# Last layer norm moved into the convolution phase; spectral products stored at one step and turned without a copy

## The chip, the cores and the metric

The kernel runs on the eight cores of one Trainium2 chip. The phases that the change touches work on the core's own 4 of the 32 samples (earlier ones run over all 32 on every core, for a normalisation over the whole batch), and no core waits for another. The metric is device time in microseconds of the slowest core. In the profile's words PE is TensorE's matmul, PEld its weight load, DVE is VectorE, ACT is ScalarE, POOL is GpSimd and SP is SyncE, which here only issues DMAs.

## What is computed

The reference is a stack of four mixed layers on an image batch of 32 x 32 x 32 x 64. The change touches the last step of all, a spectral (STU) layer on the tokens `t` (32 samples, 1024 tokens, 64 channels), and the layer norm ahead of it:

```python
def _ln_t(v, eps=1e-05):
    m = jnp.mean(v, axis=-1, keepdims=True)
    s = jnp.var(v, axis=-1, keepdims=True)
    return (v - m) / jnp.sqrt(s + eps)
...
t = t + _L3_attn_ref(_ln_t(t), L3_attn_qkv_w, L3_attn_qkv_b, L3_attn_out_w, L3_attn_out_b)
t = t + _L3_ffn_ref(_ln_t(t), L3_ffn_sigma, L3_ffn_phi, L3_ffn_M_u, L3_ffn_M_phi_plus, L3_ffn_M_phi_minus, ...)
...
# inside _L3_ffn_ref: causal convolution with 16 filters and their sign-alternated twins
U_plus = jnp.fft.irfft(Vf[None, :, :, None] * Uf_p[:, :, None, :], n=n, axis=1)[:, :sl]
out = jnp.einsum('btkd,k,kde->bte', U_plus, s, Mpp) + jnp.einsum('btkd,k,kde->bte', U_minus, s, Mpm)
```

## The kernel before

The program is a row of phases, and each phase is a block: all engines meet at its end, the phase's semaphores are cleared, and only then does the next phase start. The last three phases matter here.

**Causal attention** (`causal_attention_phase`, from L1887). The core's four samples run as a software pipeline; the order of the work on each engine is written out by hand in tables of step numbers. When a sample is done, VectorE's `finish` adds the residual into `t5[:, m]` (L2500) and makes the norm for the last layer: sums (L2400), negative means (L2405), centring into the tile `cen1` (L2410); ScalarE squares (L2321); VectorE sums the squares (L2415) and forms the variance (L2420); GpSimd raises it to the power -0.5 (`rstd`, L2031) and multiplies (`next_input`, L2036), which writes `u[:, m]`. For samples 0 to 2 this lies among the next sample's attention. For sample 3 nothing is left beside it.

**Convolution** (`convolution_phase`, from L2594). TensorE transforms each sample's `u` to spectra (`transform`, L2687): 16 matmul instructions per sample, half in each of two halves h of 4 blocks of 128 tokens, with `u` as stationary and the cosine and sine table `w_dft` as moving operand. PSUM has two sets of buffers for this (`g_prod` and `g_made`), so sample b waits until sample b - 2 has been taken. VectorE takes half 0 and ScalarE half 1 of each sample, each with three instructions (`take_spectra`: L2719, L2720 and a negation, L2745 on VectorE, L2731 on ScalarE) into `w_spec`, laid out as partition, frequency (128), a (2, the copy and its turned twin), sample (4), block (8). When all is taken, TensorE makes filters (`make`, L2656) and multiplies them with the spectra (`multiply`, L2673). ScalarE writes each finished product of 512 columns back (`write`, L2726) into the view `product`, that is, into both a of every even frequency of `w_spec`, which is no longer needed by then.

**Synthesis** (`synthesis_phase`, from L2755). SyncE loads two constants, `i_ident` and `i_basis` (L2785). ScalarE and GpSimd copy the products into a dense tile `i_staged` (`stage`, L2830, four instructions of 128 x 512 each, one per sample and half). TensorE turns each block of 128 x 128 with a transpose (L2803: the product is the stationary operand, the identity moves), ScalarE and VectorE take the result to `i_z` (L2826), TensorE goes back to tokens (L2813), VectorE masks and adds the residual (L2849, L2852), and SyncE stores (L2788). TensorE's order is turn(0), turn(1), invert(0), turn(2), invert(1), turn(3), invert(2), invert(3).

Semaphores carry all order between engines; within an engine instructions start in the order written.

## Time and profile before

| | us |
|---|---|
| time, median of 3 runs (lowest, highest) | 1789.06 (1788.41, 1792.53) |
| the profiled execution's own time | 1807.24 |
| its span on the slowest core, core 4 | 1805.4 |
| spans of the eight cores | 1783.4 to 1805.4 |
| PE busy, of that span | 1669.9 (92%) |
| DVE busy | 1084.7 (60%) |
| ACT busy | 1058.0 (59%) |
| POOL busy | 486.7 (27%) |

The span runs from the first to the last instruction of a core; 1.8 us lie around it. The profiled execution is 18 us longer than the median of the unprofiled ones, on a core that is longer than six of the other seven by over 13 us; the tail that is changed has the same order of events on all cores. A granted clock of 1.00 is 2.4 GHz on TensorE, 0.50 is 1.2 GHz.

### The profile page before, as it was taken

Reading aid. Unit: us, or ns where it says so; the run is one execution under the profiler, and the core shown is the slowest. Engines: PE = TensorE matmul, PEld = TensorE weight load, DVE = VectorE, ACT = ScalarE, POOL = GpSimd, SP = SyncE. Lnnn points to the kernel's source line nnn. Section 1 sums busy time; section 2 is a strip of 40 time slices with the busy share of each in tenths; the row PEclk is TensorE's granted clock in tenths of the full one; section 3 lists DMA queues with packets and bytes.
Section 4 is the critical chain, followed back from the end, with each engine's and each line's share of the span. In section 5 each row is a group of like instructions: output and inputs, shape, how many; then the busy total and the mean of one; then the engine's idle time right before and its main releaser. Section 6 shows DMA issues by size and latency. Waiting matters only on the chain. (4 is left out here: it accounts for less than half of the span.)

```text
span 1805.4 us, 43952 instructions; the slowest of 8 cores (1783.4 to 1805.4 us)
## 1 busy us (share of the span) xinstructions
PE 1669.9 (92%) x19058; PEld 963.2 (53%) x19058; DVE 1084.7 (60%) x2370; ACT 1058.0 (59%) x1469; POOL 486.7 (27%) x392
## 2 busy tenths in 40 slices
PE   4999999999999849999999999999977788997998
PEld 2666666666666623443343333333357334546996
DVE  4666767777777544666666666665443676723332
ACT  2444555555555419778888888888823245572332
POOL 0033344334433532333323333333240000010000
PEclk8788999999999969999999999999975678996999
DMA  7322333433340010110111110000010622100001
GB/s 197 85 63 63 83 69 71 105 69 69 66 104 25 19 29 20 44 42 24 42 36 36 53 36 24 19 13 12 1 31 4 110 50 46 22 2 2 4 4 30
DMA packets 76973, 82.31 MB, mean 46 GB/s; under 512 B 54748, under 2 KB 57436, under 8 KB 75740
## 3 DMA queue, kind: packets, MB, share of 16 engines
q1 hardware_dynamic: 76776, 79.44, 18.8%
q8 instruction: 153, 2.51, 0.6%
q14 instruction: 44, 0.36, 0.1%
HBM read 65.69 MB, written 13.73 MB: 44 GB/s over the span
## 5 line engine op out<-in xcount | busy, mean ns | idle before, releaser
L1294 ACT ACTIVATE b_e<-b_scores,b_k 128x1024 f32<-128x1024 f32 x256 | 270.8, 1108 | 91.6 <-PE b_scores L1218 90.4
L1218 PE MATMUL b_scores<-b_qa,b_ka 64*128 64x512 f32 x1024 | 255.9, 618 | 2.3 <-DVE b_k L1375 2.3
L1303 ACT ACTIVATE b_e<-b_e 128x2048 f32<-128x2048 f32 x128 | 244.9, 1913 | 8.7 <-issue 1.1
L1225 PE MATMUL b_attn<-b_e,b_xn 128*64 128x512 f32 x1024 | 247.9, 605 | 1.5 <-ACT b_e L1303 1.5
L1225 PEld LDWEIGHTS b_attn<-b_e,b_xn 128*64 128x64 f32 x1024 | 62.1, 136 | 172.0 <-issue 127.1
L1218 PEld LDWEIGHTS b_scores<-b_qa,b_ka 64*128 64x128 f32 x1024 | 88.6, 187 | 110.1 <-issue 100.9
L1094 POOL TENSOR_TENSOR b_st<-b_st,b_minus_half 128x8 f32<-128x8 f32 x64 | 105.0, 1641 | 154.4 <-DVE b_st L1344 154.4
L1089 POOL TENSOR_TENSOR b_sqr<-b_cen 128x512 f32<-128x512 f32 x64 | 66.5, 1039 | 275.2 <-DVE b_cen L1338 275.2
L2454 DVE TENSOR_REDUCE c_top<-c_rows 128x1 f32<-128x512 f32 (+3 forms) x192 | 102.1, 555 | 50.7 <-PE c_rows L2117 31.9
L2352 ACT ACTIVATE shared<-c_keys 128x512 f32<-128x512 f32 (+3 forms) x192 | 89.7, 491 | 68.6 <-PE c_keys L2136 43.2
L263 POOL TENSOR_TENSOR a_st<-a_st,a_minus_half 128x2 f32<-128x2 f32 x32 | 22.5, 703 | 330.4 <-DVE a_st L777 249.2
L326 PE MATMUL a_ps<-a_image,a_mixed_w 128*64 128x512 f32 x384 | 96.9, 638 | 4.9 <-DVE a_mixed_w L736 4.8
L2114 PE MATMUL c_rows<-c_ks,c_qs 96*128 96x512 bf16 (+3 forms) x192 | 74.5, 393 | 10.7 <-DVE c_top L2454 5.7
L595 ACT COPY a_ft<-a_ps 64x512 f32<-64x512 f32 x64 | 37.0, 578 | 74.9 <-PE a_ps L404 74.1
L606 ACT ACTIVATE a_big<-a_ps,a_b 128x512 f32<-128x512 f32 x64 | 44.0, 688 | 58.6 <-PE a_ps L435 58.6
L1351 DVE TENSOR_TENSOR b_xn<-b_cen,b_st 128x512 f32<-128x512 f32 (+1 forms) x64 | 66.9, 1045 | 16.2 <-POOL b_st L1094 16.2
L2031 POOL TENSOR_TENSOR c_st<-c_st,c_minus_half 128x8 f32<-128x8 f32 x8 | 13.1, 1638 | 233.6 <-DVE c_st L2420 233.6
L2133 PE MATMUL c_keys<-c_qs,c_ks 99*128 99x512 bf16 (+3 forms) x192 | 63.9, 342 | 9.1 <-DMA c_ks<-bounce_scratch 5.3
L2710 ACT COPY g_filt<-g_made 128x512 f32<-128x512 f32 x56 | 32.9, 588 | 65.9 <-PE g_made L2656 65.9
L815 DVE COPY a_ft<-a_ps 64x512 f32<-64x512 f32 x64 | 44.4, 693 | 43.7 <-PE a_ps L404 42.8
L270 POOL TENSOR_TENSOR a_ln<-a_ln,a_minus_half 128x8 f32<-128x8 f32 x30 | 49.3, 1643 | 77.1 <-DVE a_ln L835 77.1
L435 PE MATMUL a_ps<-a_xt,a_w 64*128 64x512 f32 x256 | 66.2, 634 | 3.1 <-DVE a_big L826 0.9
(384 smaller groups left out, 3550.3 us busy)
## 6 DMA issues: line engine op xcount, KB each, us to landing
a_image<-xp_dram SPq DMA_DIRECT2D x64, 289.0 KB, 8.1
a_xs<-xc_dram SPq DMA_DIRECT2D x16, 512.0 KB, 6.4
a_xr<-x_dram SPq DMA_DIRECT2D x32, 256.0 KB, 9.3
x_scratch<-a_x SPq DMA_DIRECT2D x32, 256.0 KB, 2.7
n_x2in<-x_scratch SPq DMA_DIRECT2D x32, 256.0 KB, 2.7
b_m_in<-stu_m_dram SPq DMA_DIRECT2D x16, 512.0 KB, 4.5
bounce_scratch<-c_parts SPq DMA_DIRECT2D x8, 384.0 KB, 4.2
c_qs<-bounce_scratch SPq DMA_DIRECT2D x24, 128.0 KB, 5.0
```

The lines of the kernel that those rows point to most:

```text
L326: pe.matmul(ps1[yp * C:(yp + 1) * C, s, 0:512], mixed_w[:, e, s * COLUMNS + t * C:s * COLUMNS + (t + 1) * C], image[:, 2 * e + s, yp:yp + ...
L435: m = pe.matmul(ps0[:, s, half * 512:(half + 1) * 512], w0[rows, hh * P:(hh + 1) * P], xt[rows, 2 * e + s, 0:512], start=True, stop=True)
L1089: pool.tensor_tensor(sqr[k].ap(), cen[k].ap(), cen[k].ap(), ALU.mult).then_inc(S[f"sqr{k}"], 1)
L1094: pool.tensor_tensor(st[k][:, 2], st[k][:, 3], minus_half.ap(), ALU.pow).then_inc(S[f"rstd{k}"], 1)
L1218: t = pe.matmul(scores[:, kb % 2, h * HT:(h + 1) * HT], ka[rows, m % 2, kb * P:(kb + 1) * P], qa[rows, m % 2, :], start=True, stop=True)
L1225: t = pe.matmul(attn[h * C:(h + 1) * C, m % 2, :], xn[:, m % 3, token_block(kb), :], e2[:, kb % 4, h * HT:(h + 1) * HT], start=(kb == 0), ...
L1294: act.activation(e1[:, kb % 4], scores[:, kb % 2], ACT.Exp, bias=k2[:, m % 2, kb * 32:kb * 32 + 1]).then_inc(S["e1"], 1)
L1303: act.activation(e2[:, pair], e1[:, pair], ACT.Exp).then_inc(S["e2"], 2)
L1351: dve.tensor_tensor(out, cen[k][:, :, from_channel:C], per_tile(st[k][:, 2], C - from_channel), ALU.mult)\
L2114: t = pe.matmul(rows_ps[:, n % 2, 0:hi - lo], qs[0:R, slot, h, qb * P:(qb + 1) * P], ks[0:R, slot, h, lo:hi], start=True, stop=not diagonal)
L2352: act.activation(p[:, (g % 2) * H + h, 0:hi - lo], keys_ps[:, n % 2, 0:hi - lo], ACT.Exp).then_inc(S["e"], 1)
L2454: dve.tensor_reduce(top[:, lo // 512, h * KB + qb:h * KB + qb + 1], rows_ps[:, n % 2, 0:hi - lo], X, ALU.max, negate=True)\
```

## The change

1. In the causal phase the last sample's `finish` becomes `residual` alone; ScalarE's last `square` and GpSimd's last `rstd` and `next_input` go.
2. The convolution phase does this norm itself, ahead of the spectra on VectorE and ScalarE, with the rest on GpSimd, and writes in place into `u[:, 3]`. TensorE waits for it (`last_u`) only before the transform of the last sample.
3. SyncE loads the inverse table in the convolution phase instead of the synthesis; the identity is the one that an earlier phase loaded.
4. The products are written into a = 0 of every frequency instead of both a of every even one. Real and imaginary part thus lie at one uniform step of 64 elements (256 bytes), so a block of 128 of them is one operand; the transposes read it in `w_spec`, and `stage` with its tile goes. The rows come out in another order, for which the inverse table is permuted on the host.

```diff
--- before.py
+++ after.py
@@ -2053,8 +2053,6 @@
                     rstd(1, m - 1)
                     next_input(m - 1, *at(j, half, -1))
             samples(body)
-            rstd(1, OWN - 1)
-            next_input(OWN - 1, HB - 1, 1)
 
         @block.tensor
         def _(pe):
@@ -2386,7 +2384,6 @@
                     exponential(OWN - 1, g, h)
             for i in range(2):
                 take_output(OWN - 1, i)
-            square(1, OWN - 1)
 
         @block.vector
         def _(dve):
@@ -2499,14 +2496,6 @@
                     dve.wait_ge(S["u_ready"], m)
                 dve.tensor_tensor(t5[:, m], t5[:, m], work[:, 0:512].rearrange("p (n c) -> p n c", c=C), ALU.add)\
                     .then_inc(S["t5"], 1)
-
-            def finish(m, j, half):
-                residual(m, j, half)
-                sums(1, m, t5[:, m])
-                means(1)
-                centre(1, t5[:, m])
-                sum_squares(1, m)
-                variance(1)
 
             for m in range(2):
                 stage_y(m, 0, m)
@@ -2588,10 +2577,10 @@
             take_reciprocals(OWN - 1)
             for i in range(2):
                 divide(OWN - 1, i)
-            finish(OWN - 1, HB - 1, 1)
-
-
-def convolution_phase(nc, w, spec, product):
+            residual(OWN - 1, HB - 1, 1)
+
+
+def convolution_phase(nc, d, w, spec, product, inverse):
 
 
 
@@ -2620,7 +2609,10 @@
         filt_top = w.filt_top
         spectra = [[(prod[h].ap().rearrange("p f a b m -> p (f a b m)"), made[0][h].ap())[k].rearrange("p (n f) -> p n f", f=NF)
                     for h in range(2)] for k in range(2)]
-        S = {n: sem(n) for n in "made taken0 taken1 prod written dft0 dft1 spec0 spec1".split()}
+        sqr = ctx.enter_context(nc.sbuf_tensor("g_sqr", [P, NBLK, C], F32))
+        ln = ctx.enter_context(nc.sbuf_tensor("g_ln", [P, 6, NBLK], F32))
+        last, last_u = w.t5[:, OWN - 1], u[:, OWN - 1]
+        S = {n: sem(n) for n in "made taken0 taken1 prod written dft0 dft1 spec0 spec1 half summed mean cen sqr squared var rstd last_u inverse".split()}
         block = ctx.enter_context(nc.Block())
 
         def filters(g, par):
@@ -2632,6 +2624,9 @@
         def made_tile(g, n, par):
             half, eq = shape(g)[2:4]
             return made[n % BANKS][par].ap().rearrange("p (x i f) -> p x i f", x=eq, i=NBLK)
+
+        def by_tile(col):
+            return col.unsqueeze(2).broadcast_to([P, NBLK, C])
 
         def steps(g):
 
@@ -2680,6 +2675,8 @@
 
             def transform(b, h):
 
+                if b == OWN - 1:
+                    pe.wait_ge(S["last_u"], 1)
                 if b >= 2:
                     pe.wait_ge(S[f"spec{h}"], b - 1)
                 for n in range(NBLK // 2):
@@ -2725,11 +2722,27 @@
             eng.wait_ge(S["prod"], h + 1)
             copy(product[:, h * FB // 2:(h + 1) * FB // 2], prod[h % 2].ap()).then_inc(S["written"], 1)
 
+        @block.sync
+        def _(sp):
+            sp.dma_start(inverse.ap(), d["stu_inverse"]).then_inc(S["inverse"], 16)
+            sp.wait_ge(S["inverse"], 16)
+
+        @block.gpsimd
+        def _(pool):
+            pool.memset(ln[:, 5], -0.5).then_inc(S["half"], 1)
+            pool.wait_ge(S["half"], 1)
+            pool.wait_ge(S["var"], 1)
+            pool.tensor_tensor(ln[:, 4], ln[:, 3], ln[:, 5], ALU.pow).then_inc(S["rstd"], 1)
+            pool.wait_ge(S["rstd"], 1)
+            pool.tensor_tensor(last_u, last_u, by_tile(ln[:, 4]), ALU.mult).then_inc(S["last_u"], 1)
+
         @block.scalar
         def _(act):
             def negate(out, src):
                 return act.activation(out, src, ACT.Copy, scale=-1.0)
 
+            act.wait_ge(S["cen"], 1)
+            act.activation(sqr.ap(), last_u, ACT.Square).then_inc(S["sqr"], 1)
             for b in range(OWN):
                 take_spectra(act, act.copy, negate, 1, b)
             for g in range(len(GROUPS)):
@@ -2744,6 +2757,15 @@
             def negate(out, src):
                 return dve.tensor_scalar(out, src, -1.0, None, ALU.mult)
 
+            dve.tensor_reduce(ln[:, 0], last, X, ALU.add).then_inc(S["summed"], 1)
+            dve.wait_ge(S["summed"], 1)
+            dve.tensor_scalar(ln[:, 1], ln[:, 0], -1.0 / C, None, ALU.mult).then_inc(S["mean"], 1)
+            dve.wait_ge(S["mean"], 1)
+            dve.tensor_tensor(last_u, last, by_tile(ln[:, 1]), ALU.add).then_inc(S["cen"], 1)
+            dve.wait_ge(S["sqr"], 1)
+            dve.tensor_reduce(ln[:, 2], sqr.ap(), X, ALU.add).then_inc(S["squared"], 1)
+            dve.wait_ge(S["squared"], 1)
+            dve.tensor_scalar(ln[:, 3], ln[:, 2], 1.0 / C, EPS, ALU.mult, ALU.add).then_inc(S["var"], 1)
             for b in range(OWN):
                 take_spectra(dve, dve.tensor_copy, negate, 0, b)
             for g in range(len(GROUPS)):
@@ -2752,7 +2774,7 @@
                         take_part(dve, dve.tensor_copy, 0, g + 1, q)
 
 
-def synthesis_phase(nc, d, product, active, t5):
+def synthesis_phase(nc, d, product, active, t5, ident, basis):
 
     with ExitStack() as ctx:
         sems = ctx.enter_context(Semaphores(nc))
@@ -2765,15 +2787,11 @@
 
         turned = [[ctx.enter_context(nc.psum_tensor(f"i_turned{k}{h}", [P, NBLK // 2, P], F32)) for h in range(2)] for k in range(2)]
         tokens = [ctx.enter_context(nc.psum_tensor(f"i_tokens{k}", [P, NBLK, C], F32)) for k in range(2)]
-        ident = sb("ident", [P, P])
-        basis = sb("basis", [P, 2, P])
-        staged = sb("staged", [P, OWN, NBLK, NF])
         z = sb("z", [P, 2, NBLK, P])
         masked = sb("masked", [P, OWN, NBLK, C])
         out = sb("out", [P, OWN, NBLK, C])
-        consts = sem("consts")
         stored = sem("stored")
-        S = {n: sem(n) for n in "staged0 staged1 turned0 turned1 z0 z1 tokens masked out".split()}
+        S = {n: sem(n) for n in "turned0 turned1 z0 z1 tokens masked out".split()}
         block = ctx.enter_context(nc.Block())
 
         def sample(name, b):
@@ -2781,8 +2799,6 @@
 
         @block.sync
         def _(sp):
-            for dst, src in ((ident, "ident"), (basis, "stu_inverse")):
-                sp.dma_start(dst.ap(), d[src]).then_inc(consts, 16)
             for b in range(OWN):
                 sp.wait_ge(S["out"], b + 1)
                 sp.dma_start(sample("out", b), out[:, b]).then_inc(stored, 16)
@@ -2790,17 +2806,14 @@
 
         @block.tensor
         def _(pe):
-            pe.wait_ge(consts, 32)
-
             def turn(b):
                 k = b % 2
                 for h in range(2):
-                    pe.wait_ge(S[f"staged{h}"], b + 1)
                     if b >= 2:
 
                         pe.wait_ge(S[f"z{h}"], b - 1)
                     for n in range(NBLK // 2):
-                        t = pe.transpose(turned[k][h][:, n, :], staged[:, b, h * (NBLK // 2) + n, :], ident.ap())
+                        t = pe.transpose(turned[k][h][:, n, :], product[:, :, :, b * NBLK + h * (NBLK // 2) + n].rearrange("p f a -> p (f a)"), ident.ap())
                     t.then_inc(S[f"turned{h}"], 1)
 
             def invert(b):
@@ -2825,22 +2838,10 @@
                 eng.wait_ge(S["tokens"], b - 1)
             copy(z[:, b % 2, h * (NBLK // 2):(h + 1) * (NBLK // 2), :], turned[b % 2][h].ap()).then_inc(S[f"z{h}"], 1)
 
-        def stage(eng, copy, h, b):
-            blocks = slice(b * NBLK + h * (NBLK // 2), b * NBLK + (h + 1) * (NBLK // 2))
-            copy(staged[:, b, h * (NBLK // 2):(h + 1) * (NBLK // 2)].rearrange("p n (a f) -> p n a f", a=2),
-                 product.rearrange("p f a m -> p m a f")[:, blocks]).then_inc(S[f"staged{h}"], 1)
-
         @block.scalar
         def _(act):
             for b in range(OWN):
-                stage(act, act.copy, 0, b)
-            for b in range(OWN):
                 take(act, act.copy, 0, b)
-
-        @block.gpsimd
-        def _(pool):
-            for b in range(OWN):
-                stage(pool, pool.tensor_copy, 1, b)
 
         @block.vector
         def _(dve):
@@ -2858,16 +2859,17 @@
                 finish(b)
 
 
-def spectral_phase(nc, d, w):
+def spectral_phase(nc, d, w, ident):
 
     with ExitStack() as ctx:
         def sb(name, shape, dt=F32):
             return ctx.enter_context(nc.sbuf_tensor("w_" + name, shape, dt))
 
         spec = sb("spec", [P, NF, 2, OWN, NBLK])
-        product = spec.ap().rearrange("p (f r) a b n -> p f r (a b n)", r=2)[:, :, 0].rearrange("p f (a m) -> p f a m", a=2)
-        convolution_phase(nc, w, spec, product)
-        synthesis_phase(nc, d, product, w.active, w.t5)
+        product = spec.ap().rearrange("p (f r) a b n -> p f r a (b n)", r=2)[:, :, :, 0]
+        inverse = sb("inverse", [P, 2, P])
+        convolution_phase(nc, d, w, spec, product, inverse)
+        synthesis_phase(nc, d, product, w.active, w.t5, ident, inverse)
 
 
 def layouts(inputs):
@@ -2998,7 +3000,7 @@
     weight = np.where(freq == 0, 1.0, 2.0)[:, None] / (2 * BLK)
     inv_im = -np.sin(at) * weight
     inv_im[0] = top / (2 * BLK)
-    inverse = np.stack([np.cos(at) * weight, inv_im]).reshape(2, NF // 2, 2, BLK)
+    inverse = np.stack([np.cos(at) * weight, inv_im]).reshape(2, NF // 2, 2, BLK).transpose(1, 0, 2, 3)
     out["stu_inverse"] = inverse.reshape(P, 2, BLK)
     return {n: np.ascontiguousarray(v, dtype=np.float32) for n, v in out.items()}
 
@@ -3026,7 +3028,7 @@
             causal.p = shared.ap().rearrange("p (k n) -> p k n", n=512)
             recurrence_phase(nc, d, wx, gram, states, w, causal, gauss)
             causal_attention_phase(nc, d, states, causal, w)
-        spectral_phase(nc, d, w)
+        spectral_phase(nc, d, w, gauss.ident)
 
 
 def kernel(**inputs):
```

How the engines' rows move, at the places that matter. VectorE, from the last sample's divisions to the first spectra, before:

```order
L2492 TENSOR_TENSOR c_ot<-c_ot,c_work 128x512 x2
L2500 TENSOR_TENSOR n_x2in<-n_x2in,c_work 128x512
L2400 TENSOR_REDUCE c_st<-n_x2in 128x8
L2405 TENSOR_SCALAR c_st<-c_st 128x8
L2410 TENSOR_TENSOR c_cen<-n_x2in,c_st 128x512
L2415 TENSOR_REDUCE c_st<-c_sqr 128x8
L2420 TENSOR_SCALAR c_st<-c_st 128x8
L1920 UNCONDITIONAL_BRANCH
L2742 UNCONDITIONAL_BRANCH
L2719 COPY w_spec<-g_prod 128x128x4
L2720 COPY w_spec<-g_prod 64x128x4
L2745 TENSOR_SCALAR w_spec<-g_prod 64x128x4
```

and VectorE in the changed kernel (the name `n_x2in` is the tile of `t5`, `n_u` that of `u`):

```order
L2489 TENSOR_TENSOR c_ot<-c_ot,c_work 128x512 x2
L2497 TENSOR_TENSOR n_x2in<-n_x2in,c_work 128x512
L1920 UNCONDITIONAL_BRANCH
L2755 UNCONDITIONAL_BRANCH
L2760 TENSOR_REDUCE g_ln<-n_x2in 128x8
L2762 TENSOR_SCALAR g_ln<-g_ln 128x8
L2764 TENSOR_TENSOR n_u<-n_x2in,g_ln 128x512
L2766 TENSOR_REDUCE g_ln<-g_sqr 128x8
L2768 TENSOR_SCALAR g_ln<-g_ln 128x8
L2716 COPY w_spec<-g_prod 128x128x4
L2717 COPY w_spec<-g_prod 64x128x4
L2758 TENSOR_SCALAR w_spec<-g_prod 64x128x4
```

The two branches are the end of one phase and the start of the next: the five norm instructions have gone from one side of it to the other, and stand ahead of the first spectra.

GpSimd, the last rows of the program, before:

```order
L2036 TENSOR_TENSOR n_u<-c_cen,c_st 128x512
L1920 UNCONDITIONAL_BRANCH
L84 ISA x2
L2840 UNCONDITIONAL_BRANCH
L2830 COPY i_staged<-w_spec 128x512 x4
L2757 UNCONDITIONAL_BRANCH
```

and in the changed kernel:

```order
L2036 TENSOR_TENSOR n_u<-c_cen,c_st 128x512
L1920 UNCONDITIONAL_BRANCH
L84 ISA
L2730 UNCONDITIONAL_BRANCH
L2732 MEMSET g_ln 128x8
L2735 TENSOR_TENSOR g_ln<-g_ln 128x8
L2737 TENSOR_TENSOR n_u<-n_u,g_ln 128x512
L2598 UNCONDITIONAL_BRANCH
L84 ISA x2
```

Its last power and product stand inside the convolution phase, behind a small fill; the four staging copies are gone.

SyncE and TensorE at the synthesis. SyncE before, and then in the changed kernel:

```order
L2782 UNCONDITIONAL_BRANCH
L2785 DMA i_ident<-ident_dram 128x128
L2785 DMA i_basis<-stu_inverse_dram 128x256
L2788 DMA out_dram<-i_out 128x8x64 x4
```

```order
L2725 UNCONDITIONAL_BRANCH
L2727 DMA w_inverse<-stu_inverse_dram 128x256
L2598 UNCONDITIONAL_BRANCH
L2800 UNCONDITIONAL_BRANCH
L2804 DMA out_dram<-i_out 128x8x64 x4
```

The load of the inverse table has moved a phase ahead and the identity's is gone, so that only the stores are left in the last phase. TensorE's rows there keep their number and order; only the operand's name changes (before, then after):

```order
L2803 MATMUL i_turned<-i_ident,i_staged 128x128 x16
L2813 MATMUL i_tokens<-i_z,i_basis 128x512 x2
```

```order
L2816 MATMUL i_turned<-n_ident,w_spec 128x128 x16
L2826 MATMUL i_tokens<-i_z,w_inverse 128x512 x2
```

The stationary operand of the transposes is now read where it was stored, at a step of 64 elements.

## Rows read from the trace of the kernel before

**Rows 1.** The page's head and its part 1, engines' busy time over the span.

```profile
span 1805.4 us, 43952 instructions; the slowest of 8 cores (1783.4 to 1805.4 us)
...
PE 1669.9 (92%) x19058; PEld 963.2 (53%) x19058; DVE 1084.7 (60%) x2370; ACT 1058.0 (59%) x1469; POOL 486.7 (27%) x392
```

**Rows 2.** DVE timeline: start us, length us, instruction, xcount, [idle before <-releaser].

```profile
1640.11 0.69 DVE L2500 TENSOR_TENSOR n_x2in<-n_x2in,c_work 128x512 f32<-128x512 f32 x1 [2.62 <-PE c_work L2182]
1640.83 0.69 DVE L2400 TENSOR_REDUCE c_st<-n_x2in 128x8 f32<-128x512 f32 x1
...
1643.87 0.17 DVE L2420 TENSOR_SCALAR c_st<-c_st 128x8 f32<-128x8 f32 x1
1649.96 0.69 DVE L2719 COPY w_spec<-g_prod 128x512 f32<-128x512 f32 x1 [5.92 <-PE g_prod L2687]
...
1652.85 0.69 DVE L2719 COPY w_spec<-g_made 128x512 f32<-128x512 f32 x1 [0.79 <-PE g_made L2687]
...
1658.51 0.68 DVE L2745 TENSOR_SCALAR w_spec<-g_made 64x512 f32<-64x512 f32 x1
```

**Rows 3.** POOL timeline of the same stretch.

```profile
1644.12 1.64 POOL L2031 TENSOR_TENSOR c_st<-c_st,c_minus_half 128x8 f32<-128x8 f32 x1 [23.71 <-DVE c_st L2420]
1645.83 1.04 POOL L2036 TENSOR_TENSOR n_u<-c_cen,c_st 128x512 f32<-128x512 f32 x1
```

**Rows 4.** PE timeline of the same stretch.

```profile
1647.95 3.68 PE L2687 MATMUL g_prod<-w_dft,n_u 128*64 128x128 f32 x32 [7.88 <-PEq L85]
...
1653.50 1.93 PE L2687 MATMUL g_prod<-w_dft,n_u 128*64 128x128 f32 x32
1655.25 1.93 PE L2687 MATMUL g_made<-w_dft,n_u 128*64 128x128 f32 x32
1659.26 2.09 PE L2656 MATMUL g_made<-w_psi,w_mats 64*64 64x64 f32 x128 [2.08 <-DVE w_spec L2745]
```

**Rows 5.** PE timeline of core 2 at the same event.

```profile
1637.22 3.64 PE L2656 MATMUL g_made<-w_psi,w_mats 64*64 64x64 f32 x128 [2.08 <-DVE w_spec L2745]
```

**Rows 6.** Chain that ended last, in order of time: start us, us, what.

```profile
1785.74 2.14 DMA i_basis<-stu_inverse_dram
...
1787.92 3.68 PE i_turned L2803 x16
1791.60 2.02 PE i_tokens L2813 x4
```

**Rows 7.** ACT timeline at the start of the synthesis.

```profile
1784.03 0.59 ACT L2726 COPY w_spec<-g_prod 128x512 f32<-128x512 f32 x1 [6.88 <-PE g_prod L2673]
1785.34 3.97 ACT L2830 COPY i_staged<-w_spec 128x512 f32<-128x512 f32 x4 [0.73 <-PEq L85]
```

**Rows 8.** PEld timeline of the synthesis: weight loads.

```profile
1787.92 3.28 PEld L2803 LDWEIGHTS i_turned<-i_ident,i_staged 128*128 128x128 f32 x16 [4.03 <-DMA i_basis<-stu_inverse_dram]
...
1793.45 0.80 PEld L2803 LDWEIGHTS i_turned<-i_ident,i_staged 128*128 128x128 f32 x7 [0.29 <-issue]
```

**Rows 9.** Stretches of the synthesis: busy us (x instructions), granted clock, DMA share, GB/s.

```profile
1784.00:1785.00 1.00, 0.00 (x0) 0.00 (x0) 0.00 (x0) 0.59 (x1) 0.00 (x0) 1.00 0.00 0
1785.00:1786.00 1.00, 0.00 (x0) 0.00 (x0) 0.00 (x0) 0.66 (x1) 0.65 (x1) 0.62 0.00 0
...
1788.00:1792.00 4.00, 4.00 (x17) 3.73 (x18) 1.06 (x2) 2.38 (x4) 1.40 (x2) 0.50 0.00 0
...
1793.00:1801.00 8.00, 7.51 (x30) 3.93 (x28) 5.80 (x9) 1.17 (x2) 0.00 (x0) 1.00 0.29 66
```

**Rows 10.** PEld timeline at the causal phase's end, at half clock.

```profile
1628.19 3.48 PEld L2159 LDWEIGHTS c_work<-c_pick,c_ot 128*128 128x128 f32 x16 [1.42 <-issue]
```

**Rows 11.** Copies of 128 x 512 by line: ns of one, minimum/median/maximum.

```profile
L2317 ACT COPY n_x2in<-c_t x4: 609/619/651, 1414.3 to 1585.1; 128x512 f32<-128x512 f32 x4
...
L588 ACT COPY a_fs<-a_ps x32: 1018/1040/1086, 59.1 to 624.1; 128x512 f32<-128x512 f32 x32
```

## The prediction, made before the changed kernel ran

> **What bounds the kernel now.** I read the page's head first: the span of the slowest core is 1805.4 us and TensorE is busy for 92% of it [rows 1]. The change adds no matmul and takes none away, so it can only win where TensorE waits. I therefore looked for its idle time in the last three phases and read each engine's timeline there. The first place is the seam between attention and convolution: TensorE sits idle for 7.88 us before its first transform [rows 4]. What fills that time is a chain: VectorE adds the last residual, sums, centres, waits for a square, sums again [rows 2], GpSimd then needs 1.64 and 1.04 us [rows 3], and then all engines meet. After the transforms TensorE waits another 2.08 us for VectorE's last spectra before the filters [rows 4]. The second place is the start of the synthesis, where the chain of waits goes through the load of the inverse table: 2.14 us of DMA, and TensorE starts at 1787.92 [rows 6] although the phase opened at 1785.34 [rows 7]. From there to the end TensorE is the chain. The profiled execution took 1807.24 us against a span of 1805.4, and 18 us more than the median of 1789.06; I take differences from the trace and subtract them from the median.
>
> **The seam, part by part.** Before, the residual ends at 1640.80 and GpSimd's product at 1646.87; TensorE starts at 1647.95, so the meeting costs 1.08 us [rows 2, 3, 4]. In the changed kernel the meeting begins at 1640.80 already, and VectorE and TensorE start at about 1641.88. VectorE then does the same five norm instructions, with ScalarE's square between: before, from 1640.83 to 1644.04, 3.21 us [rows 2]. It is free at 1645.09. Its first input, half a sample of transforms, takes half of 3.68 us even at the low clock [rows 4], so it is there at 1643.7: the 5.92 us that VectorE waited before its first spectra, and the 0.79 us before its second [rows 2], go. Twelve spectra instructions follow: the last nine ran unbroken from 1652.85 to 1659.19, 0.704 us each [rows 2], so twelve take 8.45 us and end at 1653.54 instead of 1659.19. ScalarE has the same number at 0.59 us each (the same shape) [rows 7] and ends earlier. TensorE's filters follow VectorE's last spectra by 0.07 us [rows 2, 4]. **Seam: -5.65 us.**
>
> What hides the rest: GpSimd's power and product start after the variance, at 1645.1, and end at about 1647.9 [rows 3]. TensorE needs them for sample 3, for which it also needs the buffer of sample 1, free when VectorE has taken it, 1645.09 + 6 x 0.704 = 1649.3. That is 1.4 us of slack; if it were gone, each us beyond would delay TensorE and then VectorE. Behind the new wait on TensorE only the transforms of sample 3 are queued, and VectorE and ScalarE wait for them with two samples of work in hand. GpSimd's fill of 128 x 8 stands ahead of a wait of three us. SyncE's load of the inverse table now has the whole convolution, over 120 us, to land.
>
> **The synthesis, part by part.** The two constant loads and the eight staging copies (ScalarE 3.97 us for four [rows 7], GpSimd the same number beside it) are gone. Either one alone would leave the other: without the load the first transpose would still wait for a staged copy, a quarter of 3.97 us. Both gone, TensorE can start when ScalarE did, at 1785.34 instead of 1787.92. **Start: -2.58 us.** The write of the last product stays: 0.59 us of runs of 32 elements, as before [rows 7].
>
> The new price is the step of 64 elements at which the 32 transposes load their stationary operand. No weight load in the trace of before reads single fp32 elements at a step, so I bound it. Contiguous, 16 loads at the low clock took 3.28 us, 0.205 each, and at full clock seven took 0.80, about 0.11 each [rows 8]; the 16 loads of another line took 3.48 us at the low clock, 0.218 each, with matmuls of four columns behind them [rows 10], so such a run is bound by its loads, not by its matmuls. Lower end: the step costs nothing, 0 us. The nearest rows for the other end are copies: contiguous, ScalarE copies 512 columns within SBUF in 0.62 us; with single elements at a step a copy takes 1.04 us [rows 11], and the staging copies, which gather from this very tile, take 0.99 us each [rows 7]. So a stepped element costs at least (1.04 - 0.62) / 512 = 0.82 ns (the extra alone) and at most 1.04 / 512 = 2.03 ns (with the instruction's fixed part spread over it). For 128 elements that is 0.105 to 0.26 us, where a contiguous load has 0.205 at the low and 0.108 at full clock: the lower end again adds nothing, the upper one 16 x 0.055 + 16 x 0.152 = 3.3 us. I take twice the contiguous rate of full clock, 0.218 us at either clock, because the copies show about this factor once a fixed part is allowed for: the first 16 loads go from 0.205 to 0.218 (+0.2), the later 16 from 0.108 to 0.218 (+1.8). Both groups are on the path, because TensorE never waits between 1787.92 and the last tokens. **Step: +2.0 us, ends 0 and 3.3**, and about 9 in a rival below.
>
> The Trainium skill, SBUF — State Buffer, "Door 1: The DMA port swizzle" (its note on cachelines), says that SBUF is read in lines of 16 bytes and that an access pattern needs two hits on a line to run at full rate; by that rule every element of the new operand pays, as it does in the copies of this trace [rows 11], and the sum of seam, start and step is -6.2 us. By the contiguous loads alone [rows 8, 10] it would be -8.2 us. No row of before shows the rule on TensorE itself.
>
> The clock: the granted clock was 1.00 until about a us after TensorE stopped, then 0.50 until about 1792 [rows 9], so the transposes of samples 0 and 1 and part of the first tokens ran at 1.2 GHz. With a gap of 1.3 us instead of 3.9 it may stay at full speed. If loads are bound by their step this gives back only the tokens, 2.02 against 1.72 us, -0.3; if they are not, 16 x 0.1 = 1.6 more. I take -0.3.
>
> **Sum**: -5.65 - 2.58 + 2.0 - 0.3 = -6.5 us. 1789.06 - 6.5 = 1782.6; against the profiled execution, 1800.7.
>
> **The rivals.**
> A, the step is free: weight loads run at the contiguous rate. For it: at full clock a contiguous column already takes 0.108 / 128 = 0.84 ns [rows 8], two cycles of 2.4 GHz, which is no less than the copies' extra of 0.82 ns, so the read may hide. Sum -5.65 - 2.58 = -8.2, and up to -1.9 for the clock: 1779.0 to 1780.9, taken as 1780.
> B, each element costs two accesses: a column takes two cycles, at the low clock too (0.218 us for 128 [rows 10]), and if each cycle were an access of its own, at 1.7 ns, a load takes 0.436 us and 32 take 13.9 instead of 3.28 + 16 x 0.108 = 5.0 us: +8.9. The sum is +0.7 - 0.3, so 1789.5, slower than before by a hair. It decides from (5.65 + 2.58) / 32 = 0.26 us more per load on. Against it: the copies of the same step lose a factor under two, not four. The result would be over 0.3% slower only if a load cost 0.43 us more.
> C, the clock falls in the gap before the filters. After its transforms TensorE waits 2.4 us for VectorE (1651 to 1653.5), and before that it now works in pieces. On core 2 the filter group after the same 2.08 us gap took 3.64 instead of 2.09 us [rows 5, 4]: +1.6. One core of eight did so before. If it becomes the rule, 1784.2.
> D, the change does not do what it says at the seam: VectorE is the bound in both kernels, so if its norm were also delayed by TensorE or ScalarE (the square needs the meeting too), part of 5.65 goes. Each part is a row of before, so I give it little; half of it lost is 1785.4.
>
> **How the numbers follow.** My forecast with the step at 0.218 us: 0.42. A: 0.30. C: 0.12. B: 0.10. D: 0.06. The kernel's runs differ by a few us and a measurement can tell about 0.3%, 5.4 us, from no change. So 1783.7 is the limit: A lies under it surely, my forecast by a little more than 1 us (three times in four), C mostly not: 0.30 + 0.33 + 0.04 = 0.67 faster. Slower by over 0.3% needs a load price beyond B, or a disturbed clock elsewhere: 0.04. The range leaves out B's far end and the best of A: 1778.3 to 1787.5.
>
> **What would show it.** Right at the seam: TensorE's first transform within 1.2 us of the residual's end, VectorE's variance 3.2 us later, its twelve spectra unbroken, and the first filter matmul 12.8 us after the residual's end (before: 18.5). GpSimd's product must end before VectorE takes sample 2. Right at the synthesis: the first transpose about 1.3 us after the start of ScalarE's last write, and no DMA in the chain. The step's price is the weight loads of the transposes at full clock: seven in 0.80 us says A, about 1.5 says my value, about 3 says B. The forecast is wrong if those loads move by more than 0.1 us each from 0.218, if VectorE's spectra have holes, or if the granted clock shows 0.50 in the first filters on most cores.

## The result, and the profile after

The changed kernel took 1783.34 us in the median (1779.93 the lowest), the kernel before 1789.83 beside it (1785.97 the lowest). The ratio is 0.9964 with a 95% interval of 0.9953 to 0.9975: 6.4 us less, between 4.5 and 8.4. That is faster by 0.36%, a little over the 0.3% that can be told from no change. The forecast was 6.5 us. The sum came out; two of its terms did not, and what follows shows that the misses cancelled.

The head and part 1 of the changed kernel's page, against [rows 1]:

```profile
span 1781.9 us, 43943 instructions; the slowest of 8 cores (1770.7 to 1781.9 us)
...
PE 1646.6 (92%) x19058; PEld 949.5 (53%) x19058; DVE 1081.2 (61%) x2370; ACT 1054.4 (59%) x1465; POOL 482.6 (27%) x389
```

TensorE has the same 19058 instructions. ScalarE lost four and GpSimd three net: the staging copies, with a fill gained on GpSimd. The two spans, 1805.4 and 1781.9, must not be subtracted: the profiled execution of before was 18 us over its median. Events inside one core's seam or tail can be.

**The seam.** VectorE of the changed kernel, core 7, against [rows 2] (start us, length us, instruction, what ended the idle time before):

```profile
1621.16 0.69 DVE L2497 TENSOR_TENSOR n_x2in<-n_x2in,c_work 128x512 f32<-128x512 f32 x1 [1.20 <-PE c_work L2180]
1622.90 0.69 DVE L2760 TENSOR_REDUCE g_ln<-n_x2in 128x8 f32<-128x512 f32 x1 [1.05 <-PEq L85]
...
1625.94 0.17 DVE L2768 TENSOR_SCALAR g_ln<-g_ln 128x8 f32<-128x8 f32 x1
1626.02 0.69 DVE L2716 COPY w_spec<-g_prod 128x512 f32<-128x512 f32 x1
...
1633.80 0.68 DVE L2758 TENSOR_SCALAR w_spec<-g_made 64x512 f32<-64x512 f32 x1
```

The residual ends at 1621.85. The meeting of the engines now follows at once and costs 1.05 us, the norm runs beside TensorE, and the copy at 1626.02 follows it with no idle time, where [rows 2] has 5.92 us. TensorE of the same core, against [rows 4]:

```profile
1622.90 3.28 PE L2684 MATMUL g_prod<-w_dft,n_u 128*64 128x128 f32 x32 [1.78 <-PEq L85]
...
1628.16 1.97 PE L2684 MATMUL g_prod<-w_dft,n_u 128*64 128x128 f32 x32 [0.23 <-DVE w_spec L2758]
1630.38 1.97 PE L2684 MATMUL g_made<-w_dft,n_u 128*64 128x128 f32 x32 [0.25 <-DVE w_spec L2758]
1634.53 2.62 PE L2651 MATMUL g_made<-w_psi,w_mats 64*64 64x64 f32 x128 [2.19 <-DVE w_spec L2758]
```

The idle time of 7.88 us has become 1.78. The transform of the last sample, at 1630.38, waits 0.25 us for VectorE and not for GpSimd, whose product is done at 1629.01:

```profile
1626.26 1.64 POOL L2735 TENSOR_TENSOR g_ln<-g_ln 128x8 f32<-128x8 f32 x1 [3.29 <-DVE g_ln L2768]
1627.97 1.04 POOL L2737 TENSOR_TENSOR n_u<-n_u,g_ln 128x512 f32<-128x512 f32 x1
```

**The tail.** The chain that ended last on core 7, against [rows 6]; no DMA stands in it any more:

```profile
1763.81 2.93 PE i_turned L2816 x16
1766.73 2.91 PE i_tokens L2826 x4
1769.64 1.13 PE i_turned L2816 x8
1770.78 1.72 PE i_tokens L2826 x4
```

On core 3 the clock stayed at 1.00 through the gap. Its windows (us; PE, PEld, DVE, ACT, POOL busy; granted clock, DMA share, GB/s), against [rows 9], then its weight loads, against [rows 8]:

```profile
1752.71:1753.71 1.00, 0.00 (x0) 0.00 (x0) 0.00 (x0) 0.59 (x1) 0.00 (x0) 1.00 0.00 0
1753.71:1754.71 1.00, 0.58 (x4) 0.61 (x5) 0.00 (x0) 0.00 (x0) 0.00 (x0) 1.00 0.00 0
1754.71:1755.71 1.00, 1.00 (x9) 1.00 (x9) 0.13 (x1) 0.60 (x1) 0.00 (x0) 1.00 0.00 0
```

```profile
1754.10 2.42 PEld L2816 LDWEIGHTS i_turned<-n_ident,w_spec 128*128 128x128 f32 x16 [1.52 <-issue]
...
1758.27 1.10 PEld L2816 LDWEIGHTS i_turned<-n_ident,w_spec 128*128 128x128 f32 x7 [0.21 <-issue]
```

Sixteen loads take 2.42 us, where before they took 3.28 at half clock. On core 0 the clock fell, first the window in which it did, then the loads:

```profile
1754.30:1755.30 1.00, 0.59 (x3) 0.62 (x4) 0.00 (x0) 0.00 (x0) 0.00 (x0) 0.58 0.00 0
1755.30:1756.30 1.00, 1.00 (x7) 1.00 (x6) 0.00 (x0) 0.42 (x1) 0.00 (x0) 0.50 0.00 0
```

```profile
1754.68 3.32 PEld L2816 LDWEIGHTS i_turned<-n_ident,w_spec 128*128 128x128 f32 x16 [1.52 <-issue]
```

So at 1.2 GHz the step costs 3.32 against 3.28 us for sixteen, next to nothing.

The same intervals on all eight cores, medians, with lowest and highest in brackets. In two rows cores 6 and 7 of before are left out: for the last 20 us of the filters and through the tail their granted clock never rose above 0.81, and their tails took 20.24 and 20.09 us.

| us | before | after |
|---|---|---|
| end of residual to VectorE's last spectra | 18.4 (17.9 to 18.7) | 12.63 (12.63 to 12.83) |
| end of residual to first filter matmul | 18.49 (18.05 to 18.79) | 12.68 (12.68 to 13.25) |
| start of last product write to first weight load of the transposes | 3.9 (3.88 to 4.02) | 1.38 |
| start of last product write to end of last `i_out` (the tail), before: cores 0 to 5 | 18.15 (17.53 to 18.71) | 15.05 (14.59 to 16.13) |
| first filter matmul to last product write, mean, before: cores 0 to 5 | 125.9 (124.0 to 128.7) | 125.9 (123.7 to 128.4) |

Seam -5.8, tail -3.1: together -8.9 us (by the means of the cores -5.6 and -2.9, together -8.5), where the whole kernel gained 6.4 (4.5 to 8.4).

**The filters.** Part of the difference is lost again behind the first filter matmul, as this view and the experiments show. Core 4 before, then cores 5 and 4 of the changed kernel, in the columns of [rows 9]:

```profile
1659.26:1669.26 10.00, 10.00 (x323) 9.35 (x326) 2.08 (x3) 1.77 (x3) 0.00 (x0) 0.83 0.02 5
```

```profile
1637.24:1647.24 10.00, 10.00 (x321) 9.35 (x324) 1.84 (x3) 1.65 (x3) 0.00 (x0) 0.83 0.01 3
1629.05:1639.05 10.00, 10.00 (x207) 9.00 (x208) 1.38 (x2) 1.18 (x2) 0.00 (x0) 0.56 0.01 3
```

On core 4 the granted clock fell to 0.50 in the second microsecond of the filters and stayed there for ten us or more; the window holds 207 matmuls where that of core 5 holds 321. The same holds for cores 6 and 7. From the first filter matmul to the last write these three took 127.1 to 128.4 us; cores 0, 2 and 5, with 0.83 in their window, took 123.7 to 125.0.

In the runs with the experiments one die or the other was often held at a lower clock, so their medians don't compare, and each run lists the span and mean granted clock of every core; below I also give the mean span of the cores of undisturbed dies, those where all four cores have a mean granted clock of 0.944 or more (intervals from the spread between dies; with 0.940 as the limit the four differences are -3.8, -2.4, -6.9 and -8.3):

| kernel | dies | mean span, us | against before |
|---|---|---|---|
| before, beside the experiments | 16 | 1783.6 | |
| seam alone | 12 | 1780.1 | -3.6 ± 0.9 |
| synthesis alone | 5 | 1781.5 | -2.1 ± 0.8 |
| the change | 36, of another set of runs | 1777.0 | -6.6 ± 0.7 |
| the change with two moves | 14 | 1775.6 | -8.0 ± 0.7 |

### The profile page after: what moved, and what is told of

It reads as the page before. It is cut to its first block and busy times, and to the rows that moved or that the text cites. A ratio compares the mean times of both kernels' runs of the same rounds, so it can differ in the third digit from the quotient of the medians.

```text
span 1781.9 us, 43943 instructions; the slowest of 8 cores (1770.7 to 1781.9 us)
## 1 busy us (share of the span) xinstructions
PE 1646.6 (92%) x19058; PEld 949.5 (53%) x19058; DVE 1081.2 (61%) x2370; ACT 1054.4 (59%) x1465; POOL 482.6 (27%) x389
## 5 line engine op out<-in xcount | busy, mean ns | idle before, releaser
L1225 PEld LDWEIGHTS b_attn<-b_e,b_xn 128*64 128x64 f32 x1024 | 62.1, 136 | 172.0 <-issue 127.1
L326 PE MATMUL a_ps<-a_image,a_mixed_w 128*64 128x512 f32 x384 | 91.0, 607 | 5.1 <-DVE a_mixed_w L736 5.1
L1367 DVE COPY b_ka<-b_work 128x1024 f32<-128x1024 f32 x32 | 39.2, 1225 | 49.0 <-PE b_work L1168 49.0
## 6 DMA issues: line engine op xcount, KB each, us to landing
c_qs<-bounce_scratch SPq DMA_DIRECT2D x24, 128.0 KB, 4.9
```

The source lines that it names most:

```text
L326: pe.matmul(ps1[yp * C:(yp + 1) * C, s, 0:512], mixed_w[:, e, s * COLUMNS + t * C:s * COLUMNS + (t + 1) * C], image[:, 2 * e + s, yp:yp + ...
L1225: t = pe.matmul(attn[h * C:(h + 1) * C, m % 2, :], xn[:, m % 3, token_block(kb), :], e2[:, kb % 4, h * HT:(h + 1) * HT], start=(kb == 0), ...
```

## The experiments

### The seam alone

The norm goes beside the first spectra as in the change, and the synthesis with its loads and staging copies stays as before. Against the changed kernel, its core:

```diff
+            for dst, src in ((ident, "ident"), (basis, "stu_inverse")):
+                sp.dma_start(dst.ap(), d[src]).then_inc(consts, 16)
...
+                    pe.wait_ge(S[f"staged{h}"], b + 1)
...
-                        t = pe.transpose(turned[k][h][:, n, :], product[:, :, :, b * NBLK + h * (NBLK // 2) + n].rearrange("p f a -> p (f a)"), ident.ap())
+                        t = pe.transpose(turned[k][h][:, n, :], staged[:, b, h * (NBLK // 2) + n, :], ident.ap())
```

> The norm is done in the convolution phase as in the change, but the synthesis is that of before: both loads, the staging copies and contiguous operands. My theory (two independent savings that simply add): the first filter matmul comes 12.7 us after the last residual ends on every core (before: 18.1 to 18.8), the tail from the start of the last product's write to the last VectorE instruction stays at 17.5 to 20.2 us, and the median falls by 5.8 us, ratio 0.9968. Rival (the saving at the seam is given back in the filters, because the clock or the copies behind them are disturbed): the stretch from the first filter matmul to the last write grows by 2 us or more over its 126 us, and the median falls by under 4 us.

Measured: the first filter matmul stands 12.68 or 12.69 us after the residual's end on seven cores and 13.26 on core 1, as in the change. The tail is that of before: 17.54 to 18.83 us, the first transpose 3.89 to 4.04 us after the write. Its chain on core 4 is that of [rows 6]:

```profile
1765.26 2.08 DMA i_basis<-stu_inverse_dram
...
1767.38 3.49 PE i_turned L2820 x16
1770.88 1.86 PE i_tokens L2830 x4
1772.74 0.87 PE i_turned L2820 x8
```

The ratio of whole runs is 0.9976 with 0.9886 to 1.0066, which decides nothing. What follows: the seam's 5.8 us belong to the norm's new place and to nothing in the synthesis. But in the spans of undisturbed dies only 3.6 ± 0.9 of them are left.

The rival named the filters as the place of a loss, and it was half right. On cores 0, 2, 3 and 4 the clock falls to 0.50 in the second microsecond of the filters and stays there, as on cores 4, 6 and 7 of the change: their 10 us windows have 0.56 or 0.57. (Core 1 falls too, but is back after 3 us.) The stretch from the first filter matmul to the last write took 126.9 us in the mean. Over the 24 cores of the three kernels with the norm behind the seam (the change, this one and the contiguous loads below) the mean is 126.6, and over the ten cores of the two kernels with the norm ahead of it that were undisturbed in this stretch (before, cores 0 to 5; the synthesis alone, cores 4 to 7) 125.4: 1.2 ± 1.2 us longer, where the rival asked for 2 or more.

### The synthesis alone

The norm stays in the causal phase; loads, product layout and transposes are the change's. Against the kernel before:

```diff
+        @block.sync
+        def _(sp):
+            sp.dma_start(inverse.ap(), d["stu_inverse"]).then_inc(S["inverse"], 16)
+            sp.wait_ge(S["inverse"], 16)
...
-def synthesis_phase(nc, d, product, active, t5):
+def synthesis_phase(nc, d, product, active, t5, ident, basis):
```

> The norm stays in the causal phase; only the synthesis, the stored layout and the place of the load are changed. My theory: the first filter matmul stays at 18.1 to 18.8 us after the residual; the first transpose starts 1.4 us after the start of the last write instead of 3.9; the tail is 14.6 to 16.1 us, 2.5 to 3.5 us shorter; the median falls by about 3 us, ratio 0.9983. Rival (the step costs what I forecast, 2 us): the tail is only 0.5 to 1 us shorter.

Measured: the first filter matmul at +18.05 to +18.59 us, as before, and the first transpose 1.32 us after the write. On die 1 (cores 4 to 7) the tail is 14.54, 15.79, 15.51 and 14.53 us; on die 0, which was disturbed, 17.1 to 17.3. The chain of core 4:

```profile
1760.62 2.58 PE i_turned L2799 x16
1763.21 1.72 PE i_tokens L2809 x4
1764.93 1.14 PE i_turned L2799 x8
```

Six executions gave no ratio. What follows: the tail's gain comes from the synthesis part alone, 18.15 to 14.5 where the clock stays and to 15.5 to 15.8 where it falls. Core 4 of before has a tail of 17.94 us and core 4 here 14.54. The gain of 3.40 us is the start (2.54) and the first transposes and tokens (3.68 + 2.02 in [rows 6] against 2.58 + 1.72 here: 1.40, the clock's gain less the step's price in these sixteen), less the step's price in the later transposes, 0.27 us for each of the two groups of eight (1.14 against 0.87 us in the chain of the seam alone).

### The transposes with contiguous loads

To price the step by itself: same instructions, same order, same waits, but the stationary operand is taken from 128 neighbouring elements of the same tile (other data, so the result is not the reference's).

```diff
-                        t = pe.transpose(turned[k][h][:, n, :], product[:, :, :, b * NBLK + h * (NBLK // 2) + n].rearrange("p f a -> p (f a)"), ident.ap())
+                        t = pe.transpose(turned[k][h][:, n, :], flat[:, (b * NBLK + h * (NBLK // 2) + n) * P:(b * NBLK + h * (NBLK // 2) + n + 1) * P], ident.ap())
```

> The changed kernel, except that the transposes load 128 adjacent elements of the spectra's tile instead of 128 at a step of 64 (other data, so the output means nothing). If the step has a price of its own, groups of 8 transposes at full clock fall from 1.13 to about 0.87 us as before the change, and at half clock 16 of them from about 3.49 to 3.28 us; the tail gets shorter by 0.5 us. If the longer loads come from something else in the changed kernel (the tile, the earlier start), they stay at 1.13 us.

Measured, weight loads of core 4, at full clock:

```profile
1760.97 1.73 PEld L2816 LDWEIGHTS i_turned<-n_ident,w_spec 128*128 128x128 f32 x16 [1.52 <-issue]
...
1764.74 0.80 PEld L2816 LDWEIGHTS i_turned<-n_ident,w_spec 128*128 128x128 f32 x7 [0.29 <-issue]
```

and its chain:

```profile
1761.00 1.94 PE i_turned L2816 x16
...
1762.94 1.95 PE i_tokens L2826 x4
1764.90 0.87 PE i_turned L2816 x8
1765.77 1.72 PE i_tokens L2826 x4
```

The tail is 13.66 or 13.67 us on the five cores where the clock stayed, against 14.59 in the change: **0.93 us** is the step's price for all 32 loads. It is made of 2.59 - 1.94 = 0.65 in the first sixteen, 2 x (1.13 - 0.87) = 0.52 in the others, less 1.95 - 1.72 = 0.23, since the first tokens then wait a little. The changed kernel's terms are those of its core 4:

```profile
1757.58 2.59 PE i_turned L2816 x16
1760.17 1.72 PE i_tokens L2826 x4
1761.89 1.13 PE i_turned L2816 x8
```

Per load, seven cost 1.10 us with the step and 0.80 without: 0.157 against 0.114. That refutes both the 0.218 of my forecast and the 0.436 of rival B.

At half clock the expected fall from 3.49 to 3.28 us did not come. On cores 1 and 3, where the granted clock was 0.50 in the first 3 us, the sixteen took 3.44 and 3.53 us and their contiguous weight loads 3.23 and 3.28; the stepped loads on core 0 of the change took 3.32. So at 1.2 GHz the step costs 0.04 to 0.09 us for sixteen loads.

### The two moves at the seam

VectorE's spectra set the time of the first product, and they now wait for the norm. This kernel lets VectorE take sample 0's half before it sums the squares, and lets TensorE make its first filters, which need no spectra, ahead of the wait for the last ones.

```diff
+            make(1, 0)
             for h in range(2):
                 pe.wait_ge(S[f"spec{h}"], OWN)
...
-                        make(g + 1, q)
+                        if (g, q) != (0, 0):
+                            make(g + 1, q)
...
+            take_spectra(dve, dve.tensor_copy, negate, 0, 0)
             dve.wait_ge(S["sqr"], 1)
```

> The changed kernel with two more moves at the seam. VectorE takes its half of sample 0 while ScalarE squares, ahead of the sum of squares; and TensorE makes the first group of filters, in the PSUM pair that the spectra do not use, ahead of its wait for the last spectra. Theory (VectorE's chain sets the seam, TensorE's two groups of filters lie behind it): VectorE loses its 0.70 us wait for the square, so its last spectra end 11.9 instead of 12.6 us after the residual, and the first product matmul comes another 1.0 us earlier, since one of two groups of 1.04 us is done by then: 1.7 us less than the changed kernel, about 8 us less than before, ratio 0.9953. Rival (TensorE's wait for the last sample's norm becomes the bound, since the variance now comes 1.4 us later): the last spectra end no earlier than 12.6 us, and only the 1.0 us remains.

Measured on core 0, where the residual ends at 1617.30. VectorE, GpSimd, then TensorE:

```profile
1622.50 0.69 DVE L2769 TENSOR_REDUCE g_ln<-g_sqr 128x8 f32<-128x512 f32 x1
...
1628.95 0.68 DVE L2760 TENSOR_SCALAR w_spec<-g_made 64x512 f32<-64x512 f32 x1
```

```profile
1625.25 1.04 POOL L2739 TENSOR_TENSOR n_u<-n_u,g_ln 128x512 f32<-128x512 f32 x1
```

```profile
1626.35 1.97 PE L2684 MATMUL g_made<-w_dft,n_u 128*64 128x128 f32 x32 [1.24 <-POOL n_u L2739]
1628.25 1.16 PE L2651 MATMUL g_made<-w_psi,w_mats 64*64 64x64 f32 x64
1630.29 1.16 PE L2651 MATMUL g_made<-w_psi,w_mats 64*64 64x64 f32 x64 [0.88 <-ACT w_spec L2744]
1631.38 0.30 PE L2668 MATMUL g_prod<-w_spec,w_filt 128*64 128x32 f32 x2
```

The variance comes 1.8 us later, so GpSimd's product ends at +8.99 us and TensorE now waits 1.24 us for it: the slack that the change had there is used up. VectorE's last spectra end at +12.3 us on five cores, and at the +11.8 of my theory on three, whose granted clock was 1.00 through the whole seam; the rival's +12.6 is on none. After the first make, the second one waits 0.88 us for ScalarE's last spectra. The first product starts at +14.08 us, on those three cores at +13.58 or +13.59, against +14.71 on core 0 of the change, whose filters ran at full clock, and +15.23 on core 7, at a lower one. So 0.6 to 1.1 us of the 1.7 hoped for stay, and a little more where the change lost its clock: here TensorE's wait of 2.19 us ahead of the filters is gone (on core 0 there are waits of 1.24 and 0.88 us around the last transform and first make in its place), and on none of the eight cores does the clock fall in the first five us of the filters. The spans of undisturbed dies say 1.4 ± 0.7 less than the change's (a comparison across two sets of runs); the ratio of whole runs to the kernel before, 0.9971 with 0.9892 to 1.005, is too wide to say it. It is the likely best of these kernels; that it beats the changed one in whole runs is not shown.

### Not tried

Why the clock falls early in the filters on some cores and not on others, how much of the 2.5 us at the start of the synthesis belongs to the load and how much to the staging copies, how the price of a weight load depends on its step, and how much longer GpSimd's norm could take before TensorE waits in the changed kernel were not tried. For the last, the two moves show one point: a product 1.8 us later makes TensorE wait 1.24 us.

## Why the prediction was right and wrong

**Seam, forecast -5.65, measured -5.8: right, by its mechanism.** TensorE's first transform came 1.05 us after the residual (within 1.2), the spectra were unbroken, the first filter matmul came at 12.68 (forecast 12.8, before 18.5). The 0.1 us more is that VectorE's first copy starts 0.1 us before the variance is through, where I had put it behind it. GpSimd's slack was 1630.38 - 1629.01 = 1.37 us (forecast 1.4). Rival D is out: nothing of this was lost inside the seam.

**Start, forecast -2.58, measured -2.5: right.** The first weight load of the transposes stands 1.38 us after the start of the write, before 3.9, and on every core, with no DMA in the chain.

**Step, forecast +2.0, measured +0.93: wrong; this is the term that was mis-sized.** The failing step is "I take twice the contiguous rate of full clock, 0.218 us at either clock, because the copies show about this factor". The 16 later loads should have gone from 0.108 to 0.218 us each, +1.8; all 32 cost 0.93. The copies' factor did not carry over: a stepped copy takes 1.04 us where a dense one takes 0.62 [rows 11], a factor of 1.7 (that copy reads PSUM densely and steps where it writes; the nearest stepped read is a staging copy, 0.99 us [rows 7]), but the stepped weight load at full clock takes 0.157 against 0.114, a factor of 1.4, and at half clock there is next to none. The measured value is nearer to rival A's nothing than to mine, as A's reason (a contiguous column already takes 0.84 ns) suggested; the rival was near, not right. The Trainium skill, SBUF — State Buffer, "Door 1: The DMA port swizzle", says that a pattern needs two hits on a line of 16 bytes for the full rate. The direction agrees with this case at full clock (1.10 against 0.80 us for seven loads), and at half clock hardly any price shows (3.32 against 3.28 us for sixteen).

**Clock, forecast -0.3, measured about -1.5: too little.** This is what the tail's 3.1 us leave beside the start (-2.5) and the step (+0.9). I tied it to the step: were the loads bound by it, full clock would give back only the tokens. They are not so bound: sixteen transposes take 3.49 us at half clock (core 0) and 2.59 at full clock (core 4), so where the clock stays, -0.9 from them comes on top of the tokens. It stayed on four cores of eight, the four with a tail of 14.59 or 14.60 us, and fell on the others, in part or whole (15.5 to 16.13). The start, step and clock together were forecast at -0.9 and measured at -3.1: that is rival A's tail (-2.6 to -4.5).

**Rival C** happened, on four of the eight cores in the changed kernel, and it cost more than I gave it. After the wait for the last spectra, the first filter group took 2.10 us on core 0 and 3.21 on core 1:

```profile
1629.28 2.10 PE L2651 MATMUL g_made<-w_psi,w_mats 64*64 64x64 f32 x128 [2.19 <-DVE w_spec L2758]
```

```profile
1629.11 3.21 PE L2651 MATMUL g_made<-w_psi,w_mats 64*64 64x64 f32 x128 [2.08 <-ACT w_spec L2742]
```

Cores 2, 3 and 5 are as core 0, cores 4, 6 and 7 between, at 2.62 to 2.77 us. Up to 1.1 us on four of the eight, and none on the other four. But this first group is not the whole price: on cores 4, 6 and 7 the clock stays at 0.50 behind it. Over the three kernels with the norm behind the seam and this wait, 13 of 24 cores have a granted clock of 0.56 or 0.57 in the first 10 us of the filters, and their stretch to the last write took 128.0 us in the mean; the six with 0.83 took 124.7. So the fall costs about 3 us where it comes. Of the twelve cores of the two kernels with the norm ahead that were undisturbed at the seam only one (core 2 of [rows 5]) lost its clock there. One of the signs that I had named for a wrong forecast, 0.50 in the first filters on most cores, is half met in the changed kernel (four of eight) and met in the seam alone (five) and with the contiguous loads (six). What the clock answers to was not isolated. The wait ahead of the filters alone is not it, since it was 2.08 us before and is 2.19 now; the transforms ahead of it ran unbroken before and now have one or two gaps of about 0.2 us. Where the two moves took the long wait away, no core fell early.

**Why the total matched.** That was luck. By seam and tail the change gained 8.5 us in the means, and rival A's 1780 was then the better forecast. Two us that I gave the tail too little stand against what I left out of the sum behind the seam, the longer filters, 1.2 ± 1.2 us. With them the places add up to -7.3 ± 1.2 us, against -6.6 ± 0.7 in the spans of undisturbed dies (over two sets of runs) and -6.4 (-4.5 to -8.4) in whole runs: what is left open, under 1 us, is no longer clear of the noise. The experiments fit in the same way: the seam alone yields 3.6 ± 0.9 where its place and the filters give 5.6 - 1.2 = 4.4, and the synthesis alone 2.1 ± 0.8 where its tail gives 3.1. That the filters hold the loss rests on profiles, one of each kernel: the stretch differs between cores of one kernel by 4 to 5 us, in the changed kernel's own profile its mean is that of before, and the 1.2 us come from three profiles against two.

## What to carry to other kernels

Moving a serial norm beside the work of the next phase gained its whole idle chain at that place, and the gain could be read off the rows of before to 0.2 us, with the slack of its slowest link counted apart; look also at the stage behind it, where TensorE's clock may take part of the gain back. The copy whose only job was to make TensorE's stationary operand contiguous was worth dropping: the stepped load cost 0.03 us each, against 1 us for each copy. Local gains are to be checked against the spans of all cores, not only against the forecast sum: here a matching total hid a term that was wrong by a factor of two, a clock term that was five times too small, and a loss of clock in the next stage.

## What the runs showed of the hardware

- A weight load of 128 fp32 columns at a step of 256 bytes took 0.157 us against 0.114 dense at a granted clock of 1.00 (seven loads: 1.10 and 0.80 us), and showed next to none at 0.50 (sixteen: 3.32 and 3.28 us).
- With TensorE idle for about 1.5 us ahead of the transposes, the granted clock stayed at 1.00 on four cores and fell toward 0.50 on the others, in the same program; with the idle time of 4.0 us before [rows 8] it had fallen to 0.50 [rows 9].
- Behind a wait of TensorE of about 2.2 us the granted clock fell to 0.50 in the second microsecond of the filters on 13 of 24 cores (three kernels) and stayed there for 10 us or more; the stage of about 126 us took 128.0 us there, and 124.7 on the six cores that had 0.83 over their first 10 us.
- Through the sixteen transposes of core 3 the granted clock stayed at 1.00 in the windows shown.
